# Moving GpSimd's index loads and ScalarE's copy of the transposed low-rank rows in the first layer of a two-layer LoRA network

## What was changed

GpSimd loads the adapter numbers of blocks 0 and 2 ahead of the first copy of A rows, those of block 1 behind it, and those of block 3 directly ahead of that block's copy. Before, it loaded those of blocks 0, 1 and 2 ahead of the first copy and those of block 3 behind it. On ScalarE `t_rows(c + 1)` now stands ahead of `x_high(c + 2)`, and, for the last block, ahead of the split of `proj`, the gate's exponential and the table load.

```diff
-                slots = [slots_of(c) for c in range(N0 - 1)]
+                slots = {c: slots_of(c) for c in (0, 2)}
                 pool.wait_ge(a_lo, 1)
                 gather_a(0, slots[0])
-                last_slots = slots_of(N0 - 1)
+                slots[1] = slots_of(1)
                 pool.wait_ge(rows_up, 3)
                 pool.wait_ge(wr_b0, KT * 16)
                 gather_b(0)
...
                 gather_b(1)
                 gather_a(2, slots[2])
                 gather_b(2)
-                gather_a(3, last_slots)
+                gather_a(3, slots_of(3))
                 gather_b(3)
...
                 act.wait_ge(c_done, 2)
                 k = 4
+                t_rows(0)
                 for c in range(N0):
-                    t_rows(c)
                     if c == N0 - 1:
                         act.wait_ge(x1, KT)
                         act.wait_ge(s_lo, 2 * TABLES)
...
                         if o == 2 and k < 2 * TABLES:
                             piece_high(k)
                             k += 1
+                    if c + 1 < N0:
+                        t_rows(c + 1)
                     if c + 2 < N0:
                         x_high(c + 2)
                     if c == N0 - 2:
```

## The computation

```python
def _L0_cond_ref(x, adapter_mapping, W, b, lora_As, lora_Bs):   # 32 adapters of rank 16
    base_out = jnp.einsum('bti,oi->bto', x, W) + b
    A = lora_As[adapter_mapping]          # one adapter for each of the 64 batch rows
    Bm = lora_Bs[adapter_mapping]
    lora_h = jnp.einsum('bti,bir->btr', x, A)
    lora_out = jnp.einsum('btr,bro->bto', lora_h, Bm)
    return base_out + lora_out * SCALING
...
def _L0_ffn_ref(x, channel_scale, qweight, q_perm, scales, zeros, bias):
    x = jnp.take(x * channel_scale, q_perm, axis=-1)
    W = _dequantize(qweight, scales, zeros)                       # 4 bit words
    return jnp.einsum('bsi,oi->bso', x, W) + bias
...
x = x + _L0_ffn_ref(_L0_cond_ref(x, itok_B_0_23, ...), ...)
x = x + _L1_ffn_ref(_L1_cond_ref(x, ..., itok_B_2_6, 0), ...)   # gate, up, down with LoRA; 50 Sinkhorn rounds
```

## Baseline

| what | value |
|---|---|
| median of 3 runs | 660.49 us (659.98 to 662.05) |
| the profiled execution | 659.73 us, its span 658.0 us |
| mean granted TensorE clock | 0.969 |
| busy: PE, DVE, ACT, POOL | 604.8, 456.5, 300.8, 160.0 us |
| chain that ended last | PE 43%; issue 23%; DVE 18%; DMA 5%; POOL 5%; ACT 4% |

### One profiled run, no edit

The page is one execution under the profiler, slowest core; times in us unless marked ns, Lnnn a source line. Parts: engine busy times, 40 slices in busy tenths (PEclk is TensorE's granted clock), DMA queues, the critical chain, the costliest instruction groups (busy, mean ns, idle before and its releaser), DMA issues.

```text
span 658.0 us, 17133 instructions
## 1 busy us (share of the span) xinstructions
PE 604.8 (92%) x5412; PEld 430.2 (65%) x5412; DVE 456.5 (69%) x2279; ACT 300.8 (46%) x717; POOL 160.0 (24%) x248
## 2 busy tenths in 40 slices
PE   6987789999999989999999999999999997999718
PEld 2344445797688579678758768858967873465304
DVE  3952868356053029758857965995995897999995
ACT  2443657346243144234324424325323433979427
POOL 5036983053022104203203212210320320000000
PEclk9999899999999999999999999999999998899959
DMA  8787799575622832632472272282263238501102
GB/s 273 298 270 254 257 384 253 175 195 156 151 68 63 181 94 64 154 120 53 108 176 50 66 198 73 62 206 69 62 190 95 54 86 284 198 33 49 48 0 96
DMA packets 71041, 93.25 MB, mean 142 GB/s; under 512 B 41132, under 2 KB 48940, under 8 KB 70836
## 3 DMA queue, kind: packets, MB, share of 16 engines
q1 hardware_dynamic: 62644, 66.74, 34.1%
q0 software_dynamic: 4480, 17.41, 10.4%
q10 hardware_dynamic: 3840, 8.13, 3.9%
HBM read 74.33 MB, written 17.92 MB: 140 GB/s over the span
## 4 chain that ended last, share of the span: by engine, by line
PE 43%; issue 23%; DVE 18%; DMA 5%; POOL 5%; ACT 4%; POOLq 2%; ACTq 0%; SPq 0%; DVEq 0%
PE p_gu L1390 12%; PE p_y L1446 8%; PE p_y L1390 4%; DVE sums L1055 4%; PE p_o L1569 4%; DVE inv L1057 4%; DVE hr L1058 4%; POOL acts L616 3%; DMA stage<-in_wuT 2%; PE p_o L1596 2%; PE p_y L1662 2%; PE p_a L1468 2%; DMA bg<-b_tab 1%; PE p_a L1361 1%; PE p_o L1611 1%
## 5 line engine op out<-in xcount | busy, mean ns | idle before, releaser
L616 POOL TENSOR_TENSOR acts<-prod,acts 128x256 f16<-128x256 f32 (+1 forms) x88 | 65.3, 743 | 293.3 <-ACT acts L692 292.6
L1446 PE MATMUL p_y<-wd,acts 128*128 128x512 f16 (+1 forms) x528 | 118.1, 379 | 0.0
L1058 DVE TENSOR_TENSOR hr<-hr,inv 128x48 f32<-128x48 f32 (+1 forms) x588 | 100.3, 211 | 0.0
L1057 DVE RECIPROCAL inv<-sums 128x12 f32<-128x12 f32 (+1 forms) x588 | 98.2, 209 | 0.0
L1055 DVE TENSOR_REDUCE sums<-hr 128x12 f32<-128x48 f32 (+1 forms) x588 | 97.5, 206 | 0.8 <-issue 0.2
L1390 PE MATMUL p_gu<-xs,wg 128*128 128x256 f16 (+1 forms) x768 | 94.3, 273 | 3.4 <-DMA bg<-b_tab 3.1
L1390 PE MATMUL p_gu<-xs,wu 128*128 128x256 f16 (+1 forms) x768 | 94.5, 273 | 0.0
L1446 PEld LDWEIGHTS p_y<-wd,acts 128*128 128x128 f16 (+1 forms) x528 | 50.3, 98 | 56.5
L1139 DVE SCALAR_TENSOR_TENSOR prod<-p_gu,sil 128x256 f32<-128x256 f32 x64 | 27.2, 425 | 83.4 <-ACT sil L736 80.7
L1390 PEld LDWEIGHTS p_gu<-xs,wg 128*128 128x128 f16 (+1 forms) x768 | 72.8, 101 | 12.5 <-issue 5.4
L1390 PEld LDWEIGHTS p_gu<-xs,wu 128*128 128x128 f16 (+1 forms) x768 | 72.0, 101 | 6.4
(11 more groups left out here) (193 smaller groups left out, 883.3 us busy)
## 6 DMA issues: line engine op xcount, KB each, us to landing
bg<-b_tab POOLq DMA_DIRECT2D x36, 344.0 KB, 7.9
bg<-b_tab SPq DMA_DIRECT2D x32, 344.0 KB, 7.2
ad<-a_tab SPq DMA_DIRECT2D x64, 88.0 KB, 2.3
bd<-b_tab SPq DMA_DIRECT2D x64, 67.0 KB, 2.3
xT<-in_xT SPq DMA_DIRECT2D x4, 1024.0 KB, 9.0
ag<-a_tab SPq DMA_DIRECT2D x64, 64.0 KB, 2.2
base_tok<-room SPq DMA_DIRECT2D x14, 256.0 KB, 9.8
stage<-in_b1t SPq DMA_DIRECT2D x4, 816.0 KB, 10.7
```

The source lines that it names most:

```text
L616: pool.tensor_tensor(acts[0:m, 1, f, :], prod[0:m, (par * FT + f) % 2, :], acts[0:m, 0, f, :], ALU.subtract).then_inc(act_lo, 1)
L1057: yield nc.vector.reciprocal(inv[:, tiles], sums[:, tiles])
L1058: yield nc.vector.tensor_tensor(h, h, inv[:, tiles].unsqueeze(3 if rows else 2).broadcast_to(shape), ALU.mult)
L1446: nc.tensor.matmul(p_y[:, t, :], acts[0:m, sx, i, t * P:(t + 1) * P], wd[0:m, sw, i, :], start=(i == 0 and k == 0), stop=False)
```

## Timing with the edit

Run time went down by 0.59%.

With the change the kernel takes 656.37 us (median of 7 runs, 655.73 to 658.65), beside 660.49 us before in the same comparison. The ratio is 0.9941, 95% interval 0.9925 to 0.9957: faster by 0.6%, about 3.9 us. The profiled execution has a span of 654.5 us.

What follows compares the result with a forecast made beforehand. TensorE was taken to set the pace behind the first layer, in which it twice waits for GpSimd. Gains of 1.9 and 3.41 us, summed to 5.3, less stage-transfer losses, gave 660.5 - 5 = 655.5 us, 8 in 10 between 651.5 and 659.3.

Steps and rivals of the forecast that it cites:

- main step: GpSimd, first layer: with one batch of 16 loads fewer in front, the first copy starts 6.2 to 9.8 us earlier.
- two steps about ScalarE: ScalarE, first layer: the earlier copy of the transposed result nets about zero; the delayed table load lies off the path.
- deduction for stage transfers: ScalarE's waits for stage transfers, where DMA engines are 90% busy, can lose some gain: half a microsecond to one off.
- two gains: TensorE, first layer: product with g starts 1.9 us earlier, second A product loses its 3.41 us wait; sum 5.3 us.
- The batches: GpSimd: a batch of 16 adapter-number loads costs 6.2 to 9.8 us, so the first copy starts at 31.3 to 34.9.
- The earlier copy of the transposed result: ScalarE: copy 1.9 us earlier, split of x 1 us later; about zero, up to 0.5 us lost for a block.
- The table load: ScalarE, last block: the table load before the bias delays ScalarE by under 2 us, off the path.
- Block 3's loads: GpSimd: the adapter-number loads for block 3 move into slack; no cost was given.
- Behind the first layer: After the first layer TensorE sets the pace, so the rest of the gain carries to the end, about 5 us.

## Afterwards

### Why the prediction was right, and where a step of it missed

The prediction was 655.5 us, and 656.37 was measured. Its main step held; two steps about ScalarE missed. Together they cost about 2.2 us where the prediction had about zero, and the forecast is off by only 0.9 us because the GpSimd part gave about 6.0 us (4.1 to 7.9 by its interval) where the prediction, after a deduction for stage transfers, had 5. Part of the nearness of the number is luck.

**The main cause: 16 loads fewer in front of GpSimd's first copy.** The prediction said that 48 loads of adapter numbers, not VectorE's split of the A table, set the start of that copy. It was so: with the change the copy starts when the split ends, at 30.1 us instead of 41.1, and with 16 useless loads added in front it starts at 42.0 again and the kernel takes 1.0049 of the time before. The GpSimd part alone gives a ratio of 0.9909 (0.988 to 0.9938), about 6.0 us. The prediction had 5.3 us for it, and perhaps 1.2 more if TensorE's second product of x with gathered A rows (the second A product) became shorter, which it did, from 2.72 to 1.56 us. That is the right size.

How it reaches the end can be read from six traces: those of before and after, of each part alone, of the change with its last copy put back, and of the change with 16 more loads. TensorE's work just ahead is the second folding product, which builds g. With 48 loads in front the second A product starts at 62.96, 63.25 and 63.65 us, whether TensorE began its second folding product at 32.0 or at 33.8: GpSimd's own chain of loads and copies fixes it. With 32 loads in front it starts at 55.9, 56.4 and 60.2. The two profiled executions of before and after must not be subtracted step by step: TensorE was 2.2 us further along at 31.6 us in the one of after, before any of the changed work had an effect. The kernel before could not have used such a lead, the changed one does.

Of the two gains that the prediction added up, the second came whole: the wait of 3.41 us ahead of the second A product is 0.41 with the change, and none with the GpSimd part alone. The first, 1.9 us at the first product with g, came in part. That product now starts when VectorE's last low part of g is there, as predicted; counted from the start of the second folding product this is 13.4 us with the change and 14.7 with the GpSimd part alone, against 15.1 before, so the term measured 1.7 us in one trace and 0.4 in the other.

**The batches did not cost what the prediction took.** It reckoned 6.2 to 9.8 us for any batch of 16: the lower end from 6.19 us of idle time at the later batch, the upper from a third of 29.52 us. How long a batch takes depends on where it stands. In the kernel before the first 32 loads ran from 11.4 to 29.4 us, 9.0 for a batch, and the third batch, which the change takes out of this place, from 29.4 to 41.1, 11.7 us. So the first copy could start 11.0 us earlier, at 30.1 and not between 31.3 and 34.9, and then it was VectorE that released it.

The batch behind the first copy showed 6.19 us of idle time before and shows 11.10 now. The idle time of the engine was not its whole cost: part of the loads were issued while the copies still ran. The trace of before shows 6 of them between 41.2 and 47 us, in which the first copy ran, and these are the loads of the two stretches there:

```profile
L566 POOLq TENSOR_LOAD <-slot x6: 282/294/848, 43.2 to 46.8; - x6
...
L566 POOLq TENSOR_LOAD <-slot x11: 282/283/297, 46.8 to 52.3; - x11
```

The same batch in the changed kernel:

```profile
L566 POOLq TENSOR_LOAD <-slot x16: 282/408/1183, 32.2 to 44.8; - x16
```

(Each line: how many, shortest, median and longest in ns, first and last start; the load at 46.8 is in both of the first two lines.) From the first load to the end of the last one's register operations the batch took 9.6 us before (43.2 to 52.8). After the change the copies ran 11 us earlier, and the loads behind them were slower, up to 1183 ns: 13.1 us for the batch (32.2 to 45.3). So of the 11.0 us that the first copy gained, the second kept 6.9 (end at 56.26 instead of 63.16), near the lower end of the 6.2 to 9.8 predicted, by two errors that offset each other. That was still enough to leave TensorE with 0.41 us of waiting.

**The earlier copy of the transposed result: counted as zero, it costs.** The prediction saw that the split of x behind it comes 1 us later and called the balance even, with at most 0.5 us lost for a block. With ScalarE's new order alone and GpSimd as before, the kernel is slower: ratio 1.0033 (1.0012 to 1.0054), about 2.2 us. TensorE needs both, the copied result for one product and the low part of x for the next A product, and the second ends last. In the changed kernel it waits 3.7 us less for the first and 4.8 us more for the second over blocks 1 to 3. From the second A product to block 3's first adapter product the two kernels with the old order took 49.5 and 50.5 us (the first of them with the A product at half the clock, 0.50 granted, 2.72 us instead of 1.56), the four with the new one 51.6, 51.6, 51.6 and 52.3. That is 1 to 2 us for two blocks, the most that the prediction allowed or more. The two with the old order differ mainly by block 3's A product, 1.57 us in one and 2.63 in the other.

**The table load: called off the path, it was on it.** This is the step that failed outright. ScalarE used to do the split of proj, the gate's exponential and the table load while TensorE had not yet finished block 3's transposes; with the copy ahead of them it first waits for TensorE (3.60 us in the changed kernel), and the three, 1.76 us of work with a table load of 1.28, then stand in front of the split of x. The first A product of the second layer waits 1.62 us for that. The prediction looked at the bias behind the table load, and not at the split of x, which that product needs first. With the last copy alone put back, the stretch from block 3's first adapter product to the first gate product of the second layer is 9.29 us, as before the change, instead of 10.97; all three traces with ScalarE's new order for the last block show 10.97 or 10.98. The time of that kernel, ratio 0.9921 (0.989 to 0.9951), agrees but is too wide to show it by itself.

The Trainium skill puts two ScalarE functions of different table sets one table load of 1283 ns apart ("ScalarE activation tables: per-element evaluation and per-set limits", What a function is on this engine). The trace agrees, with 1.28 us for the load.

**Stage transfers took nothing back.** The prediction held back 0.5 to 1 us for ScalarE's waits on them. In the two profiled executions they are as long as before: 3.2 and 2.6 us before, 2.3 and 3.6 us after. The timed runs put what is missing of the 6.0 us on ScalarE's new order.

**Block 3's loads did move into slack**, as predicted: in the changed kernel GpSimd's last copy for block 3 ends at 85.1 us, and TensorE's A product of that block starts at 93.27, released by VectorE's low part of x.

**Behind the first layer the shift carries through**, as predicted: from the first gate product to the end it is 536.0 us before and 535.6 after, and between 534.8 and 536.1 us in all six traces.

What stays open: how the 2.2 us of the ScalarE part divide between the last block and the blocks ahead of it. The traces say 1.7 us for the last block and, by three of the four, 1.1 to 2.1 for the others, together 2.8 to 3.8; the timed loss of this part alone is 0.8 to 3.6 us by its interval, and the timed gain from putting the last copy back is not clear of zero.

### What to carry to other kernels

A copy that is ready on one engine and starts late with "issue" as the releaser can be held by work that the profile doesn't count as busy, here 48 register loads of about 0.6 us each: keep in front only what the first consumer needs, and spread the rest over later idle time. On an engine with a fixed order, moving a step forward also moves its wait forward: see what that engine used to do while it waited, and which of two operands of the next products ends last. When a change has two parts, time them apart; here one gave about 6.0 us and the other took about 2.2.

### What was not expected of the hardware

- One load of an adapter number into a register of GpSimd took at least 282 ns, with 147 and 18 ns for the two register operations behind it, and 48 of them made 29.5 us of idle time on the engine, 0.61 us each. They are not evenly long, and what a batch costs depends on where it stands. These are the loads of the kernel before in two stretches, 11 to 28 us and 33.3 to 41 us:

```profile
L566 POOLq TENSOR_LOAD <-slot x30: 282/283/500, 11.4 to 27.8; - x30
...
L566 POOLq TENSOR_LOAD <-slot x9: 287/520/920, 33.3 to 40.4; - x9
```

What makes the later ones slow was not tested. The Trainium skill names a floor of about 600 ns for such a load ("DMA: Bandwidth & Descriptors", Latency and other measured facts); the single loads here go well below it, with 283 ns for the median of the first 30, and only the average of the whole step with its register operations, 0.61 us, comes to that.

- The same A product of 48 small matmuls took 1.56 us at one place and 2.74 us at another. In the changed kernel (us, PE busy, PEclk, DMA share, GB/s):

```profile
56.00:58.00 2.00, 1.56 (x48) 1.00 1.06 430
73.00:76.00 3.00, 2.75 (x49) 0.50 1.00 332
```

The granted clock is 1.00 (2.4 GHz) at the second A product, ahead of which TensorE had waited 0.41 us, and 0.50 (1.2 GHz) at the third, ahead of which it had waited 2.07 and 2.60 us. So a wait here can cost more than its length. Not every long wait did: in the kernel before, the first A product took 1.56 us behind 3.15 us of idle time.
